# VectorE's product of silu and up and its maximum of h, by halves of 512 columns instead of quarters of 256

### What is the reference?

```python
def step(carry, xs):                      # L0_xattn, over the 256 steps
    r, state = carry
    qt, kt, vt = xs                       # q = layernorm(x), k = v = ctx
    r = decay * r + kt * vt
    retained = (qt * r).reshape(B, D)
    inp = retained @ Wi.T + bi
    gate = jax.nn.sigmoid(inp @ Wg.T + bg)
    blended = gate * state + (1.0 - gate) * inp
    state = jnp.tanh(blended @ A.T + inp @ Bm.T)
    return (r, state), state @ Wo.T + bo
...
def _act_quant(x):
    scale = 127.0 / jnp.clip(jnp.max(jnp.abs(x), axis=-1, keepdims=True), 1e-05)
    return jnp.clip(jnp.round(x * scale), -128.0, 127.0) / scale
def _bitlinear(x, w):
    return jnp.einsum('bsi,oi->bso', _act_quant(x), _weight_quant(w))
def _L0_ffn_ref(x, w_gate, w_up, w_down):
    gate = jax.nn.silu(_bitlinear(x, w_gate))
    up = _bitlinear(x, w_up)
    return _bitlinear(gate * up, w_down)  # h = gate * up, 1024 columns
...
x = x + _L0_xattn_ref(_layernorm(x), ctx, ctx, ...)
x = x + _L0_ffn_ref(_layernorm(x), w_gate, w_up, w_down)
```

### What does the change do?

For tiles 0 to 29 VectorE multiplies silu by up in two instructions of 512 columns and finds the maxima in two, where it had four of 256 columns each; the final maximum is taken over two values instead of four. The order is changed with it: in the loop the first quarter's product stood one phase earlier, at the end of phase p - 1 ahead of `normed`, and now belongs to the half that stands after `y_rounded`; the maximum of the first half stands after step 6's `kept_high`, the product of the second half after step 7's, and the maximum of the second half after step 0's.

```diff
@@ -895,32 +895,6 @@
                 nc.vector.tensor_scalar(gu_step[tile % 2][:, :], w_mean[:, 0:2], y_step[:, :], None,
                                         ALU.mult).then_inc(gu_step_done, 1)
 
-            def up_quarter(tile, q):
-                if not active(tile):
-                    return
-                n, at = q // 2, q % 2 * QUARTER
-                after(dve, u_done[n], tile)
-                after(dve, silu_done[n], tile)
-                after(dve, h_round_done, tile - 1)
-                quarter = slice(q * QUARTER, (q + 1) * QUARTER)
-                nc.vector.tensor_tensor(h[:, quarter], silu[:, quarter], u_bank[n][:, at:at + QUARTER],
-                                        ALU.mult).then_inc(up_done[q], 1)
-
-            def max_quarter(tile, q):
-                if not active(tile):
-                    return
-                after(dve, up_done[q], tile)
-                after(dve, h_top_done, tile - 1)
-                nc.vector.tensor_reduce(h_max[:, q:q + 1], h[:, q * QUARTER:(q + 1) * QUARTER], AX.X, ALU.max,
-                                        apply_absolute_value=True).then_inc(h_max_done[q], 1)
-
-            def h_largest(tile):
-                if not active(tile):
-                    return
-                for q in range(4):
-                    after(dve, h_max_done[q], tile)
-                nc.vector.tensor_reduce(h_top[:, :], h_max[:, :], AX.X, ALU.max).then_inc(h_top_done, 1)
-
             def h_clipped(tile):
                 if not active(tile):
                     return
@@ -955,6 +929,8 @@
                                         ALU.mult).then_inc(d_step_done, 1)
 
             def up_half(tile, n):
+                if not active(tile):
+                    return
                 after(dve, u_done[n], tile)
                 after(dve, silu_done[n], tile)
                 after(dve, h_round_done, tile - 1)
@@ -1028,28 +1008,25 @@
                     kept_here(p - 1, 5)
                     prepare(p - 1, 5)
                     y_rounded(dve, p - 2)
-                    up_quarter(p - 3, 1)
-                    max_quarter(p - 3, 0)
+                    up_half(p - 3, 0)
                     mean_weights(p - 1, 6)
                     kept_high(p - 1, 6)
                     prepare(p - 1, 6)
-                    max_quarter(p - 3, 1)
+                    max_half(p - 3, 0)
                     retained(p + 1)
-                    up_quarter(p - 3, 2)
                     mean_weights(p - 1, 7)
                     kept_high(p - 1, 7)
                     prepare(p - 1, 7)
-                    up_quarter(p - 3, 3)
+                    up_half(p - 3, 1)
                     norm_mean(p + 2, 1)
                     carry_over(p + 2)
                     clamp_z(p)
-                    max_quarter(p - 3, 3)
                     mean_weights(p, 0)
                     kept_high(p, 0)
                     prepare(p, 0)
-                    max_quarter(p - 3, 2)
+                    max_half(p - 3, 1)
                     gate_up_step(p - 2)
-                    h_largest(p - 3)
+                    h_largest_of_halves(p - 3)
                     scan(p + 2)
                     h_clipped(p - 3)
                     mean_weights(p, 1)
@@ -1072,7 +1049,6 @@
                 kept_full(dve, nc.vector, p, 3)
                 kept_low(dve, nc.vector, p, 3)
                 prepare(p, 3)
-                up_quarter(p - 2, 0)
                 normed(p - 1)
             kept_high(29, 4)
             y_largest(28)
@@ -1083,22 +1059,19 @@
             candidate(30)
             kept_high(29, 6)
             retained(31)
-            up_quarter(27, 2)
             gate_up_step(28)
             kept_high(29, 7)
-            up_quarter(27, 1)
+            up_half(27, 0)
             clamp_z(30)
-            up_quarter(27, 3)
+            up_half(27, 1)
             kept_high(30, 0)
-            max_quarter(27, 1)
             output(25)
-            max_quarter(27, 2)
             kept_high(30, 1)
-            max_quarter(27, 3)
-            max_quarter(27, 0)
+            max_half(27, 1)
+            max_half(27, 0)
             residual(29)
             kept_high(30, 2)
-            h_largest(27)
+            h_largest_of_halves(27)
             norm_stats(29, 2)
             norm_mean(29, 2)
             h_clipped(27)
@@ -1116,23 +1089,19 @@
             candidate(31)
             kept_high(30, 6)
             y_rounded(dve, 29)
-            up_quarter(28, 0)
-            up_quarter(28, 1)
+            up_half(28, 0)
             kept_high(30, 7)
-            up_quarter(28, 2)
             clamp_z(31)
-            max_quarter(28, 1)
             kept_high(31, 0)
-            up_quarter(28, 3)
-            max_quarter(28, 0)
+            up_half(28, 1)
+            max_half(28, 0)
             output(26)
             kept_high(31, 1)
             gate_up_step(29)
-            max_quarter(28, 3)
-            max_quarter(28, 2)
+            max_half(28, 1)
             residual(30)
             kept_high(31, 2)
-            h_largest(28)
+            h_largest_of_halves(28)
             norm_stats(30, 2)
             down_step(27)
             norm_mean(30, 2)
@@ -1150,19 +1119,15 @@
             y_scaling(30)
             y_rounded(dve, 30)
             kept_high(31, 5)
-            up_quarter(29, 0)
-            up_quarter(29, 2)
-            up_quarter(29, 1)
+            up_half(29, 0)
             kept_high(31, 6)
-            max_quarter(29, 0)
             gate_up_step(30)
-            up_quarter(29, 3)
-            max_quarter(29, 3)
+            up_half(29, 1)
             kept_high(31, 7)
-            max_quarter(29, 2)
-            max_quarter(29, 1)
+            max_half(29, 1)
+            max_half(29, 0)
             output(27)
-            h_largest(29)
+            h_largest_of_halves(29)
             h_clipped(29)
             h_inverse(29)
             h_scaling(29)
```

### Where does the old version spend its time?

The page is one execution under the profiler, slowest core; times in us unless marked ns, Lnnn a source line. Parts: engine busy times, 40 slices in busy tenths (PEclk is TensorE's granted clock), DMA queues, the critical chain, the costliest instruction groups (busy, mean ns, idle before and its releaser), DMA issues.

```text
span 396.4 us, 16619 instructions
## 1 busy us (share of the span) xinstructions
PE 371.7 (94%) x5855; PEld 329.8 (83%) x5945; DVE 341.7 (86%) x1316; ACT 259.8 (66%) x694; POOL 206.3 (52%) x676
## 2 busy tenths in 40 slices
PE   6797889999999999999999999999999999999985
PEld 3686779899898999998889999999999898998643
DVE  4666698899998999999999999999999999978965
ACT  2656667667676667667767666766776766666652
POOL 4243555555556556555566555655556555544400
PEclk9978999999999999999999999999999999999999
DMA  7901002233222223333432324343333121120321
GB/s 260 394 24 43 25 21 68 68 84 83 68 74 61 59 69 84 83 82 84 68 86 66 66 57 70 83 81 84 81 81 82 57 56 43 44 41 21 51 68 40
DMA packets 51922, 30.30 MB, mean 76 GB/s; under 512 B 34304, under 2 KB 50816, under 8 KB 51456
## 3 DMA queue, kind: packets, MB, share of 16 engines
q1 hardware_dynamic: 50976, 27.93, 28.3%
q10 hardware_dynamic: 864, 1.31, 1.0%
HBM read 17.17 MB, written 4.19 MB: 54 GB/s over the span
## 4 chain that ended last, share of the span: by engine, by line
PE 81%; issue 6%; DVE 5%; ACT 3%; POOL 2%; DMA 2%; another core or an unknown queue 0%; DVEq 0%; POOLq 0%; ACTq 0%
PE z_bank L1210 27%; PE z_bank L1260 15%; PE front L1253 7%; PE front L1240 7%; PE down_bank L1380 7%; PE z_bank L1294 6%; PE u_bank L1339 5%; PE g_bank L1339 3%; PE front L1305 1%; DMA hq_t<-hq 1%; PE g_bank L1317 1%; PE z_bank L1356 1%; ACT state L426 1%; ACT w_q L557 1%; DMA x_in<-x 1%
## 5 line engine op out<-in xcount | busy, mean ns | idle before, releaser
L230 POOL TENSOR_TENSOR kept<-state,scaled_gate 128x32 f32<-128x32 f32 x220 | 58.6, 266 | 123.9 <-ACT state L426 122.7
L426 ACT ACTIVATE state<-z_bank 128x32 f32<-128x32 f32 x256 | 50.6, 198 | 97.1 <-PE z_bank L1210 92.9
L1210 PEld LDWEIGHTS z_bank<-kept_hi,a_part 128*128 128x128 f16 x2040 | 83.5, 96 | 26.4 <-DVE kept_hi L764 11.1
L1210 PE MATMUL z_bank<-kept_hi,a_part 128*128 128x16 f16 x2040 | 89.6, 170 | 6.7 <-DVE kept_hi L764 4.1
L1210 PE MATMUL z_bank<-kept_lo,a_part 128*128 128x16 f16 x2040 | 90.4, 170 | 1.7 <-POOL kept_lo L238 1.1
L1210 PEld LDWEIGHTS z_bank<-kept_lo,a_part 128*128 128x128 f16 x2040 | 68.8, 96 | 8.3 <-POOL kept_lo L238 2.0
L238 POOL TENSOR_TENSOR kept_lo<-kept,kept_hi 128x32 f16<-128x32 f32 x220 | 54.6, 248 | 27.1 <-DVE kept_hi L764 14.0
L764 DVE TENSOR_TENSOR kept_hi<-state,scaled_gate 128x32 f16<-128x32 f32 x255 | 49.3, 193 | 16.2 <-ACT state L426 12.7
L1380 PE MATMUL down_bank<-w_q,hq_t 128*128 128x256 bf16 x256 | 55.6, 270 | 2.3 <-DMA hq_t<-hq 1.6
L502 ACT ACTIVATE silu<-g_bank,gu_step 128x512 f32<-128x512 f32 x64 | 44.0, 687 | 13.5 <-remote 12.1
L906 DVE TENSOR_TENSOR h<-silu,u_bank 128x256 f32<-128x256 f32 x120 | 49.8, 416 | 0.2
(11 more groups left out here) (108 smaller groups left out, 718.0 us busy)
## 6 DMA issues: line engine op xcount, KB each, us to landing
x_in<-x SPq DMA_DIRECT2D x32, 128.0 KB, 2.3
ctx_in<-ctx_t SPq DMA_DIRECT2D x32, 128.0 KB, 2.2
x_res<-x SPq DMA_DIRECT2D x32, 128.0 KB, 2.1
out<-x_out SPq DMA_DIRECT2D x32, 128.0 KB, 1.7
w_f<-w_gate SPq DMA_DIRECT2D x1, 1024.0 KB, 8.1
w_f<-w_up SPq DMA_DIRECT2D x1, 1024.0 KB, 9.5
w_f<-w_down SPq DMA_DIRECT2D x1, 1024.0 KB, 11.3
hq_t<-hq SPq DMA_TRANSPOSE x30, 3.2
```

The source lines that it names most:

```text
L230: ops.tensor_tensor(kept[:, :, :], state_before(eng, tile, s), scaled_gate[tile % 2][:, :, s, :], ALU.mult).then_inc(kept_done[s], 1)
L426: nc.scalar.activation(state[tile % 2][:, :, s, :], z[tile % 2][:, :, s, :], ACT.Tanh, scale=z_scale).then_inc(state_done[s], 1)
L1210: last = nc.tensor.matmul(z[tile % 2][:, n, s, :], a_part[part][:, k, n * P:(n + 1) * P], kept_part[:, k, :], start=False, stop=True, skip ...
```

### How fast was the old version?

| | us |
|---|---|
| time, median of 3 runs (lowest to highest) | 398.37 (397.99 to 399.21) |
| the profiled execution's own time | 398.14 |
| its span in the profile | 396.4 |
| TensorE busy | 371.7 (94%) |
| VectorE busy | 341.7 (86%) |
| ScalarE busy | 259.8 (66%) |
| GpSimd busy | 206.3 (52%) |
| TensorE's share of the chain that ended last | 81% |

### What happened to the run time?

Slower: a run takes 2.0% more time than it did.

The changed kernel takes 405.78 us (median of 4 runs, 404.87 to 407.30), the kernel before 398.18 us in the same session: a ratio of 1.0195 (95% interval 1.0151 to 1.0239), or 7.6 us more. The profiled execution took 406.44 us, with a span of 404.6 us.

What follows compares the result with a forecast made beforehand. TensorE, 94% busy, was taken to set the end, VectorE mattering only where its order delays TensorE. A later seed, 0.24 us a phase, 6.5 us, plus zero for the last tiles, gave 404.9 us, 8 in 10 between 400.5 and 407.0.

Steps and rivals of the forecast that it cites:

- VectorE's saved work would not show: Over 30 tiles: little of VectorE's 0.57 us less work per tile comes back, since VectorE's total isn't the limit.
- 17 us of saved work: VectorE, maxima and products joined from four to two: 0.57 us less per tile, 17 us over 30 tiles.
- the second half's product, 0.69 instead of 0.42 us, sets back all that stands behind it by 0.27 us: Behind step 7's kept_hi: the longer product makes clamp_z, seed and first hi_products 0.27 us later.
- this delay reaches TensorE by the seed: Phase turn: TensorE's weight load already waits 0.17 us for the seed; 27 x 0.27 = 7.3 us at most.
- ahead of step 7's kept_hi nothing is delayed: Before step 7's kept_hi: it keeps its place; the maximum grows by 0.27 us, but a quarter's product of 0.42 leaves.
- the rival: Shortened VectorE brings its phase and step 7's kept_hi forward, hiding the seed's delay: near 397.0 us; no separate chance given.
- the last tiles cancel: After the loop: tile 27's halves delay clamp_z and kept_hi, tile 28's second product no longer precedes clamp_z; zero net.
- 6.5 us were expected: Loop's 27 phases: 0.24 us a phase taken, as small stalls elsewhere may absorb part of the 7.3 us maximum.

### Why was the forecast near in size, and which of its steps missed?

The main cause of the measured loss is the place of VectorE's longer instructions at the turn from one tile of the recurrence to the next. From step 7's high part of the state (kept_hi) to step 1's, VectorE works through its list in order, and that stretch went from 3.02 to 3.31 us. TensorE then waits 0.19 us for step 1's kept_hi (median), where it waited 0.03 us before, and a phase goes from 10.95 to 11.21 us (medians). Shortening the second half's maximum by 256 columns, with all else as changed, gave back 4.7 of the 7.6 us (4.2 of the 6.05 in the loop's phases); putting clamp_z ahead of the product, so that only the seed came earlier, gave back nothing (405.74 against 405.78 us). (The seed is ScalarE's write of the clamped sums into `z_bank`, on which step 0's products add.)

The stretch is longer for what the order now puts into it, rather than for the joining itself; this is an estimate and not shown by a run. From the start of a quarter's product or maximum to the next start it is 0.33 us, for a half 0.60. Three quarters' instructions stood between the two kept_hi, 0.99 us, and two halves' stand there now, 1.20 us; four quarters would take 1.32. The second half takes along a quarter's product that stood ahead of step 7's kept_hi. Another 0.10 us comes from step 0's kept_hi, which waits for a later state, as told below with `ret`.

- That VectorE's saved work would not show, since its total is no limit: right. Its busy time fell by 3.1 us and the kernel lost 7.6. The forecast's 17 us of saved work were too many, because the sum of durations counts the overlap of neighbouring instructions: a quarter's maximum took 0.41 us, and the next instruction started 0.33 us after it; for a half these are 0.68 and 0.60.
- That the second half's product, 0.69 instead of 0.42 us, sets back all that stands behind it by 0.27 us: right. With that product alone joined, and all else as before, the kernel took 404.13 us against 398.58, ratio 1.0140 (1.0119 to 1.0161).
- That this delay reaches TensorE by the seed: this step failed. The seed did come 0.27 us later (1.68 against 1.41 us after step 6's new_state), and TensorE's wait for it grew from 0.17 to 0.31 us. But the new state of step 0 came only 0.11 us later. In the kernel before, the weight loads of the low part followed those of the high part by 0.35 us (212.11 to 212.46), and they started just after GpSimd had finished that part, from 212.16 to 212.40; with the late seed they followed by 0.20 us, so TensorE made good a part of the delay that was said to be lost whole. What held TensorE the full 0.26 us was the next wait, for step 1's kept_hi behind the scan. The forecast stopped at the first wait that the delay reaches and did not follow VectorE's list to the second. Where only the second half's product was joined, step 0's new state did come 0.21 us later, as there step 0's kept_hi, behind a quarter's maximum, was late as well.
- That ahead of step 7's kept_hi nothing is delayed: its own start kept its place, 0.23 us after the state in both kernels, so the rival, that a shorter VectorE brings it forward and hides the seed's delay, fell too. But `ret`, between the longer maximum and that kept_hi, was not looked at. TensorE's input product waits for it and started 0.30 us after the state instead of 0.14, and step 7's new state came 0.10 us later. With ret put ahead of the maximum the kernel took 402.81 us, 3.0 us less.
- That the last tiles cancel: missed. From tile 29's step 6 to the end the changed kernel takes 43.9 us against 42.9, and where the last tiles kept their quarters (the run with one product joined) it is 42.8 us. Counted from tile 29's step 6, the new state comes 0.32 us later at tile 30's step 0, 0.58 at its step 2 and 0.84 at tile 31's step 1. At the first of these, tile 27's second product stands directly ahead of tile 30's first kept_hi, with 512 columns instead of 256, and that kept_hi starts 0.67 us after the state that it needs instead of 0.30. In the changed kernel, with that state at 362.02:

```profile
362.10 0.68 DVE L938 TENSOR_TENSOR h<-silu,u_bank 128x512 f32<-128x512 f32 x1
362.69 0.18 DVE L764 TENSOR_TENSOR kept_hi<-state,scaled_gate 128x32 f16<-128x32 f32 x1
```

and in the kernel before, with that state at 354.77:

```profile
354.69 0.41 DVE L906 TENSOR_TENSOR h<-silu,u_bank 128x256 f32<-128x256 f32 x1
355.07 0.19 DVE L764 TENSOR_TENSOR kept_hi<-state,scaled_gate 128x32 f16<-128x32 f32 x1
```

No run changed the order of the last tiles alone, so the causes of the three steps are read from the timelines and not shown by a run.

- That the forecast of 404.9 us was within 0.9 us of 405.78 is thus partly luck: 6.5 us were expected and 7.6 measured. In the loop 0.24 us a phase was expected and 0.22 measured, but by way of another wait, and the last tiles gave 1 us that was not in the sum.

The seed is not without weight. With ret and step 1's kept_hi both early, it made the difference between 401.08 us, with clamp_z behind the product, and 396.56 us, with clamp_z ahead of it. Several releases reach TensorE within some tenths of a microsecond at this turn, and bringing one forward pays only as far as the next allows.

TensorE's busy time tells nothing of these waits. One run took away all three delays: ret and clamp_z each ahead of the instruction of h that it stood behind, and the second half's maximum shortened by 256 columns. From tile 2 to tile 29 the changed kernel and this run do the same TensorE work (the columns after the first two are each engine's busy us and instructions; the first line is the changed kernel's):

```profile
47.05:360.70 313.65, 311.35 (x5089) 274.34 (x5088) 280.01 (x997) 212.28 (x581) 178.80 (x578) 1.00 0.29 68
```

```profile
45.80:350.86 305.06, 303.17 (x5089) 276.13 (x5089) 272.02 (x997) 212.16 (x582) 176.66 (x578) 1.00 0.31 69
```

Both show TensorE busy for 99% of the stretch, with 8.6 us between them; the weight loads are busy for 87% and 91% (274.34 of 313.65, 276.13 of 305.06). The Trainium skill, on its page "Trainium Kernel Development and Optimization", section Performance Expectations, calls matmul busy time a bad metric for a kernel's distance from its roofline, because matmuls are pipelined, and names the busy share of the weight loads as one of the good ones; by these two lines the trace agrees.

What stays open: no run keeps the whole maximum and takes all three delays away, so the share of the left-out 256 columns in the 396.56 us is not known. Nor did a run keep four quarters in the new order, so joining and moving are told apart by the estimate above alone.

### What carries over to other kernels?

An engine that is not the limit still sets the time by the order of its list: a longer instruction delays every release behind it, until the engine waits for something itself. Follow that list past the first release to the next one that the limiting engine waits for, and take ahead of it what the limiting engine needs soonest. Joining instructions saves little where neighbours overlap already, and their length is paid in latency wherever a short urgent instruction stands behind. A joined instruction also stands as a whole in one place, so count what it brings into the stretch between two urgent ones.

### What did the runs show of the hardware?

On VectorE a product of 256 columns in float32 took 416 ns and one of 512 columns 682 ns: 266 ns for 256 columns more, 1.04 ns a column, and some 150 ns that don't depend on the length. The Trainium skill's page "VectorE: DVE Perf Modes", in its section on the TRN2 errata, gives (N + 151) / 0.96 ns for a float32 add of two tensors with N columns. By an estimate with this formula these products would take 424 and 691 ns; the rows lie 8 and 9 ns below it, so the trace agrees within 2%. Yet 120 instructions fewer took only 3.1 us from VectorE's busy time, 26 ns for each, since part of each instruction overlapped its neighbour: a quarter's maximum took 0.41 us, and the next instruction started 0.33 us after it.
